# Moving the transfers of the score maxima from SyncE to ScalarE, and gathering the later layers' loads into one block

### What does this kernel compute?

```python
mod = silu(c) @ W_ada + b_ada                    # shifts, scales, gates
h = modulate(norm(x), shift_msa, scale_msa)
q, k, v = split(h @ W_qkv + b_qkv)               # layers 1 and 3 also norm q and k by head
attn = softmax(einsum('blhd,bmhd->bhlm', q * scale, k))
x = x + gate_msa * (einsum('bhlm,bmhd->blhd', attn, v) @ W_proj + b_proj)
h = modulate(norm(x), shift_mlp, scale_mlp)
x = x + gate_mlp * (gelu(h @ W_fc1 + b_fc1) @ W_fc2 + b_fc2)
```

### What was edited?

The DMA of the maxima is issued by ScalarE right behind its copy, with a wait for that copy and, for the late part of a tile done in two parts, for the exponentials' matmuls of the early part. SyncE no longer has max_rows in its list. The loads of layers 1 and 2 go out in one block behind the last placing of layer 0's query or key rows. The planner's costs follow: ScalarE's part of max_rows is 0.45 in place of 0.28, SyncE's part of 0.7 is gone, the landing is 2.6 in place of 1.9. So the orders of all engines are computed anew.

```diff
@@ -168,7 +168,7 @@
     "turn_k": (("PE", 0.3), ("DVE", 0.45)), "spread_d": (("PE", 0.25), ("DVE", 0.68)), "spread_a": (("PE", 0.25), ("ACT", 0.6)),
     "max": (("PE", 0.23), ("DVE", 0.66)), "max_early": (("PE", 0.18), ("DVE", 0.52)),
     "max_late": (("PE", 0.23), ("DVE", 0.66)), "max_split": (("DVE", 0.36),),
-    "max_rows": (("PE", 0.15), ("ACT", 0.28), ("SP", 0.7)),
+    "max_rows": (("PE", 0.15), ("ACT", 0.45)),
     "exp": (("PE", 0.25), ("ACT", 0.57)), "pv": (("PE", 1.1),), "pv_early": (("PE", 0.85),), "pv_late": (("PE", 0.4),),
     "out_copy": (("ACT", 0.6),), "turn_out": (("PE", 0.47), ("DVE", 0.65)),
     "turn_early": (("PE", 0.47), ("DVE", 0.3)), "turn_late": (("PE", 0.47), ("DVE", 1.2)),
@@ -180,7 +180,7 @@
     "fc2_a": (("PE", 0.78),), "fc2": (("PE", 0.52), ("DVE", 0.35)), "add": (("DVE", 0.35),),
     "load": (("SP", 3.8),),
 }
-LANDS = {"load": 12.0, "max_rows": 1.9, "rows_q": 2.2, "rows_k": 2.2}
+LANDS = {"load": 12.0, "max_rows": 2.6, "rows_q": 2.2, "rows_k": 2.2}
 INPUTS_AT = {("var", 0, 0, 0): 4.5, ("mods", 0, 0): 5.5, ("qkv", 0, 0): 6.5, ("var", 0, 1, 0): 8.4, ("var", 0, 2, 0): 8.4,
              ("var", 0, 3, 0): 8.4, ("mods", 0, 1): 12.0, ("gate", 0, 0): 12.0, ("gate", 0, 1): 12.0}
 
@@ -330,7 +330,7 @@
                 put(split, *[last(s) for s in scores], following(f"maxima{t}{part}{hh}", (rows, "PE")))
                 put(rows, last(split), following(f"moved{part}{hh}", last(rows)))
                 if part == LATE and t < PARTED[l]:
-                    also(last(rows), *[(s, "PE") for s in early_exps(l, t, hh)])
+                    also(last(rows), *[(s, "ACT") for s in early_exps(l, t, hh)])
             for g in range(NG):
                 pv = (weighted(t, part, l), l, t, g)
                 rows = ("max_rows", l, t, part, g * G // HALF)
@@ -367,8 +367,11 @@
             before[d].append(part)
     rank = {}
 
+    def last_of_rows(part):
+        return (part[0], "ACT") if part[0][0] == "max_rows" else None
+
     def gap(part, n):
-        return LANDS.get(part[0][0], 0.0) if part[1] == "SP" else HOP if n[1] != part[1] else 0.0
+        return LANDS.get(part[0][0], 0.0) if part[1] == "SP" or part == last_of_rows(part) else HOP if n[1] != part[1] else 0.0
 
     def way(part):
         stack = [part]
@@ -741,8 +744,6 @@
             sp.wait_ge(keys_cleared, FIRST_CLEARS)
             minus_rows(0)
 
-            later_loads = {(0, SOON): [(load_ada, 1)], (1, SOON): [(load_qkv, 1)], (0, LATE): [(load_rest, 1), (load_ada, 2)],
-                           (1, LATE): [(load_qkv, 2)], (2, LATE): [(load_rest, 2)]}
             for step in order["SP"]:
                 kind, l = step[0:2]
                 if step == ("rows_k", 1, 0):
@@ -762,18 +763,12 @@
                     for i in range(SPLIT):
                         sp.dma_start(flat_rows(k_rows[l % 2], t)[i * SPLIT * HD:(i + 1) * SPLIT * HD],
                                      k_flat[:, keyed.index(step) % 2]).then_inc(k_placed[t], 16)
-                if kind == "max_rows":
-                    t, part, hh = step[2:]
-                    sp.wait_ge(act_read, use(ACT_BANK, *step) + 1)
-                    if part == LATE and t < PARTED[l]:
-                        sp.wait_ge(key_psum, max(use(KEY_BANKS, *s) for s in early_exps(l, t, hh)) + 1)
-                    sp.dma_start(q_rows[MROW:KROWS, t, hh * HALF:(hh + 1) * HALF],
-                                 mx_moving[:, part, hh]).then_inc(max_moved[part][hh], 16)
-                if kind == "max_rows" and l == 0 and step[4] == NH2 - 1:
+                if step == [s for s in order["SP"] if s[0] in ("rows_q", "rows_k") and s[1] == 0][-1]:
                     sp.wait_ge(tails_cleared, LAYERS - 1)
-                    load = later_loads.get(step[2:4])
-                    for part, m in load or []:
-                        part(m)
+                    for m in range(1, LAST):
+                        load_ada(m)
+                        load_qkv(m)
+                        load_rest(m)
                 if kind == "load":
                     sp.wait_ge(mlp_psum, max(no("fc2", 0, t, 0) for t in range(NT)) + 1)
                     sp.wait_ge(mods_psum, max(no("mods", 0, i) for i in range(2)) + 1)
@@ -1034,6 +1029,11 @@
                         act.wait_ge(max_moved[part][hh], moved(*step[1:]) - 16)
                     act.wait_ge(max_rows, no(*step) + 1)
                     act.activation(mx_moving[:, part, hh], ps16[0:2 * HALF, ACTB, 0:P], ACT.Copy).then_inc(act_read, 1)
+                    act.wait_ge(act_read, use(ACT_BANK, *step) + 1)
+                    if part == LATE and t < PARTED[l]:
+                        act.wait_ge(key_psum, max(use(KEY_BANKS, *s) for s in early_exps(l, t, hh)) + 1)
+                    act.dma_start(q_rows[MROW:KROWS, t, hh * HALF:(hh + 1) * HALF],
+                                  mx_moving[:, part, hh]).then_inc(max_moved[part][hh], 16)
                 if kind == "exp":
                     n = no(*step)
                     bank = use(KEY_BANKS, *step)
```

### What does the profiler show before the change?

The page is one execution under the profiler, slowest core; times in us unless marked ns, Lnnn a source line. Parts: engine busy times, 40 slices in busy tenths (PEclk is TensorE's granted clock), DMA queues, the critical chain, the costliest instruction groups (busy, mean ns, idle before and its releaser), DMA issues.

```text
span 486.2 us, 11344 instructions; the slowest of 8 cores (478.1 to 486.2 us)
## 1 busy us (share of the span) xinstructions
PE 419.0 (86%) x4323; PEld 296.4 (61%) x4323; DVE 316.0 (65%) x854; ACT 252.1 (52%) x583; POOL 82.1 (17%) x102
## 2 busy tenths in 40 slices
PE   6769999999968699889987988969999997878665
PEld 3337656876746466567754744658787874736333
DVE  7684887675367668787548657885767554683531
ACT  6423767456734554557842744535667752425232
POOL 2343000005535520000101000000003600200200
PEclk8975999798998988999999997989999999997999
DMA  6122140600120600000030101000000110000000
GB/s 155 54 57 70 29 138 2 226 2 5 30 85 2 184 15 17 2 2 2 8 94 15 30 21 38 2 2 1 2 2 2 29 57 2 28 0 3 0 2 6
DMA packets 11787, 17.29 MB, mean 36 GB/s; under 512 B 2060, under 2 KB 10553, under 8 KB 11586
## 3 DMA queue, kind: packets, MB, share of 16 engines
q1 hardware_dynamic: 11735, 16.58, 11.7%
HBM read 8.64 MB, written 0.07 MB: 18 GB/s over the span
## 4 chain that ended last, share of the span: by engine, by line
PE 63%; DVE 16%; ACT 9%; issue 6%; DMA 2%; SPq 2%; POOL 1%; ACTq 0%; DVEq 0%; POOLq 0%
PE ps L903 10%; PE ps L886 8%; PE ps L828 8%; PE ps L866 8%; PE ps L829 8%; PE ps L966 6%; DVE mx L1218 6%; PE ps L810 3%; DVE hid L1335 3%; ACT probs L1045 3%; PE ps L979 2%; PE ps L982 2%; PE ps L913 1%; DMA k_rows<-k_flat 1%; DMA q_rows<-mx_moving 1%
## 5 line engine op out<-in xcount | busy, mean ns | idle before, releaser
L1218 DVE TENSOR_REDUCE mx<-ps 128x2 f32<-128x512 f32 (+3 forms) x212 | 137.2, 676 | 29.6 <-PE ps L866 27.6
L1045 ACT ACTIVATE probs<-ps 128x512 f32<-128x512 f32 x208 | 115.0, 590 | 56.0 <-PE ps L886 53.1
L866 PE MATMUL ps<-k_rows,q_rows 128*128 128x256 bf16 (+4 forms) x320 | 79.8, 329 | 11.5 <-DVE mx L1218 6.9
L886 PE MATMUL ps<-q_rows,k_rows 128*128 128x128 bf16 x832 | 76.3, 230 | 7.9 <-DMA q_rows<-mx_moving 3.7
L886 PEld LDWEIGHTS ps<-q_rows,k_rows 128*128 128x128 bf16 x832 | 58.5, 103 | 30.2 <-ACT probs L1045 11.2
L1456 POOL TENSOR_TENSOR rstd<-mv,half 128x1 f32<-128x1 f32 x29 | 16.0, 550 | 287.9 <-DVE mv L1282 235.4
L903 PE MATMUL ps<-probs,v_unit 128*32 128x128 f32 x1664 | 63.3, 283 | 1.3 <-ACT probs L1045 1.0
L1335 DVE SCALAR_TENSOR_TENSOR hid<-hid,hid_x 128x640 f32<-128x640 f32 x50 | 40.8, 821 | 22.4 <-ACT hid L1097 17.0
L810 PE MATMUL ps<-identb 128*128 128x512 bf16 x112 | 36.5, 415 | 19.1 <-DVE mx L1218 6.2
L828 PE MATMUL ps<-hT,main 128*128 128x128 f32 x250 | 50.5, 284 | 1.2 <-ACT hid L1097 0.5
L903 PEld LDWEIGHTS ps<-probs,v_unit 128*32 128x32 f32 x1664 | 42.1, 112 | 14.8 <-issue 7.0
(11 more groups left out here) (173 smaller groups left out, 521.7 us busy)
## 6 DMA issues: line engine op xcount, KB each, us to landing
q_rows<-q_flat SPq DMA_DIRECT2D x39, 108.0 KB
k_rows<-k_flat SPq DMA_DIRECT2D x30, 108.0 KB
main<-in_main SPq DMA_DIRECT2D x1, 2666.0 KB, 9.3
main<-in_main SPq DMA_DIRECT2D x3, 720.0 KB, 6.2
ada<-in_ada SPq DMA_DIRECT2D x3, 432.0 KB
main<-in_main SPq DMA_DIRECT2D x4, 216.0 KB
q_rows<-mx_moving SPq DMA_DIRECT2D x40, 4.0 KB
ada<-in_ada SPq DMA_DIRECT2D x1, 288.0 KB
```

Source lines behind the costliest of these rows:

```text
L866: last = pe.matmul(bank[:, i * width:(i + 1) * width], q_rows[0:rows, t, first_head + i], k_rows[l % 2][0:rows, kts[0]:kts[-1] + 1, first_ ...
L886: last = pe.matmul(bank[:, i * P:(i + 1) * P], k_rows[l % 2][:, kt, g * G + i], q_rows[:, t, g * G + i], start=True, stop=True)
L1045: act.activation(flat(probs[:, n % RING]), ps[:, KEYB + bank % 2], ACT.Exp).then_inc(key_read, 1)
L1218: dve.tensor_reduce(mx[:, t, part, first_head:first_head + count], scores, AX.X, ALU.max).then_inc(max_read, 1)
```

### How fast was the old version?

| | before |
|---|---|
| time, median of 3 runs | 489.81 us (487.06 to 489.9) |
| the profiled execution: time, span of its slowest core | 487.94 us, 486.2 us |
| TensorE busy | 419.0 us (86%) |
| VectorE busy | 316.0 us (65%) |
| ScalarE busy | 252.1 us (52%) |
| chain that ended last | TensorE 63%, VectorE 16%, ScalarE 9%, issue 6%, DMA 2%, SyncE's queue 2% |
| largest load (2666 KB) issue to landing | 9.3 us |

### What happened to the run time?

The edit cost 3.2% of the run time.

The changed kernel is slower: 1.0318 times the time of before, with a 95% interval of 1.0275 to 1.0361. Two of its four executions took 505.0 and 504.22 us, against a median of 489.86 us before; the other two (517.86 and 527.05 us) are left out of the ratio, since in each the cores of one die ran at a lower granted clock than those of the other (0.88 against 0.93 and 0.84 against 0.93).

A forecast was written before the change was run, and what follows sets the result against it. It took TensorE to hold 63% of the chain that ended last, VectorE 16% and ScalarE 9%. Terms: 489.8 + 4.8 - 3.7 + 1 = 491.9, called 491.5 us, no change, range 481 to 503 us.

The forecast's parts named there:

- 28 us on ScalarE, of which 0.17 reaches the end, 4.8 us: 40 issues moved to ScalarE take 0.7 us each, 28 us; at ScalarE's average 0.17 per microsecond, 4.8 us reaches the end.
- -3.7 us, the transfer at 162.8 us freed of SyncE's line: Maxima transfer behind two key-row issues and the last layer's weights took 5.9 us; TensorE's 3.7 us wait counted as gain.
- The block of loads: +1 us, mostly hidden: Loads gathered at about 38 us, beside the first maxima: a transfer among them may take 4 us longer, mostly hidden, +1 us.
- The new order, which I can't sum: New planner costs redo every engine's static order; given no size, it only widens the range both ways.
- The strongest way to end slower: half of the 28 us reach the end, 504 us: ScalarE's 28 us fall where exponentials pace TensorE and half reach the end, about 504 us; no chance of its own given.

### Why was the prediction wrong?

It forecast 491.5 us and no change, within 481 to 503 us; the kernel takes 505 us, 3.2% above before.

**The main cause.** ScalarE is held by each of the 40 issues, which costs 11.0 us alone and 6.6 us of the some 15 us in the changed kernel. From the start of its copy to its next step it takes at least 0.95 us, where it was 0.15 us at best; in the mean it is 1.48 us, where it was 1.00 us. With the issue moved to ScalarE alone, in the order of before and with each group of loads held back until a transfer has landed, the kernel took 500.1 us against 489.1 us. With SyncE issuing as before, but ScalarE made to stand as long at the same 40 places, it took 500.5 us. So the hold is the cause of the issue's price; the other queue and later landings make no difference that these runs can see. It is the largest of three parts, though less than half of the whole: the block of loads and the new order are the others.

**The parts in the changed kernel.** With the new order of steps alone the kernel was 0.74% slower (493.4 us). With the issue on ScalarE added it was 2.09% slower (500.18 us). With the loads in one block as well it is 3.18% slower. So the order costs 0.7%, the issue 1.3% (1.0209/1.0074 = 1.013) and the block 1.1%, about 3.6, 6.6 and 5 us; the last two are good to some 3 us each. Each alone in the order of before, the issue costs 11.0 and the block 7.4 us. The three alone sum up to 22 us, more than the 15 us of the whole, so they overlap. For the block the traces show some of it: TensorE's wait among the loads is 6.5 us in the mean with the block alone, and 3.8 us in the changed kernel. Where the rest overlaps was not measured.

**Where the sum went wrong.** Its terms were 4.8 us for the issue, 3.7 us gained from SyncE's line, 1 us for the block and nothing for the order: 2.1 us in all (491.9 us, which the forecast rounds to 491.5), where about 15 were measured. The issue and the gain together were put at 1.1 us and came to 6.6, the block at 1 and came to about 5, the order at 0 and came to 3.6.

**"28 us on ScalarE, of which 0.17 reaches the end, 4.8 us": the mechanism right, the size too small.** The guess that the issue takes as long on ScalarE as on SyncE was right (621 and 616 ns). Where ScalarE's next step is ready the hold is 0.83 and not 0.7 us, 33 us for 40, since before the change ScalarE started such a step before the copy's 0.25 us were over. The next steps came 18 us later in sum (40 times 0.45 us) with the issue alone moved, as ScalarE often had to wait there anyway. The share was too small: 11.0/28 = 0.39 of the 28 us in the order of before, 6.6/28 = 0.24 in the new one, even with whatever was gained on SyncE's line taken off. The 0.17 was ScalarE's average over the whole kernel, its layers of matmul and gelu as well. But an exponential follows directly on 23 of the 40 copies of maxima, where TensorE takes turns with ScalarE on two PSUM banks. On the eight cores TensorE's weight loads of that pass waited 18.4 us for exponentials with the hold, and 11.4 us without.

**"-3.7 us, the transfer at 162.8 us freed of SyncE's line": the step that failed first.** It took a wait of 3.7 us for the price of standing behind other issues. But ScalarE's copy had ended at 162.43 us and SyncE issued at 162.76 us, so the line cost 0.33 us (0.14 to 0.55 us on the eight cores), and over all 320 transfers 0.17 us in the mean, where it is 0.03 us when ScalarE issues. The 5.9 us are from issue to landing, beside the last layer's weights, and that way did not get shorter: 4.7 us in the mean before, 4.8 us with the issue alone moved, 5.3 us in the changed kernel. The 3.7 us were also those of one core; the mean wait was 2.4 us. With the issue alone moved it was 2.3 us, so nothing was gained. In the changed kernel it is 1.4 us. In the new order there was more line to be freed of: with SyncE issuing, the transfer stood 2.1 to 2.3 us in it and TensorE waited 3.5 us, against 1.6 us with ScalarE issuing and the loads apart. That gain is contained in the 6.6 us.

**"The block of loads: +1 us, mostly hidden": the same wait not seen at its new place.** The block cost 7.4 us alone and about 5 us in the changed kernel. A maxima transfer among the loads took 8.43 us, and TensorE, which goes through its list in order, waited 4.69 us for it. So "may take 4 us longer" was near, and "mostly hidden" failed. The danger had been read off the trace before: 5.9 us for a transfer beside the last layer's weights, with a wait of 3.7 us behind it. It was counted as a gain at that place, and not as the price at the new one.

**"The new order, which I can't sum": left at zero, and measured 3.6 us slower.** Up to about 1 us of it may be SyncE's line, as TensorE's wait for the transfer beside the last layer's weights was 3.5 us in that run where it had been 2.4 us.

**"The strongest way to end slower: half of the 28 us reach the end, 504 us".** The time came out near it, but by other terms: about a quarter of the 28 us, with the block and the order added. That the two numbers meet is luck.

One page of the Trainium skill bears on this: "DMA: Bandwidth & Descriptors", section "Issuing engines are not separate DMA queues", says that transfers started by different engines run on the same 16 DMA engines and interleave. The traces agree: amid the block of loads a maxima transfer took 10.48 us when SyncE issued it and 8.43 us when ScalarE did. The same section says that issuing from several engines saves the sequencer's time, usually small beside the transfer. Here that time was moved and not saved: SyncE waited for ScalarE's copy at 35 of its 40 issues before, so it had the 0.6 us to spare, and ScalarE often had not.

### What carries over to other kernels?

A DMA issue takes the time of the engine that issues it, though the profile does not count it as busy: here 0.6 us for the issue, and 0.8 us with the wait for the copy, wherever the next step was ready. Take it to an engine that stands idle at that place, and price it by what comes next on that engine, not by the engine's average share of the chain. Before large loads are gathered into one block, look which small transfers on the critical path will fly beside them: another queue did not protect them here. Before a wait is put down to a queue's line, subtract the end of the step that made the data from the start of the issue: here that gave 0.3 us, while the transfer itself took 5.9 us. And in an experiment that moves an issue, keep the order in which small and large transfers leave, or the run measures a stall of its own.

### What had not been expected

One 4 KB transfer that left together with a 2666 KB load, on another queue, cost TensorE 8.15 us in one wait (7.0 to 8.8 us on the eight cores). It happened in the changed kernel with its loads spread again, which took 510.3 us; with each group of loads held back until the landing of a transfer it took 500.18 us. In the profiled executions of the two the last residual sum started at 500.1 and 492.6 us, averaged over the cores, 7.4 us apart, which is about the size of the stall.

TensorE's instructions themselves took longer when ScalarE was held. Averaged over the eight cores, the span grew from 483.1 to 493.9 us in the kernel with the hold alone, and TensorE's busy time from 416.8 to 422.7 us with the same 4323 matmuls. The mean granted clock fell from 0.938 to 0.931, that is, more of the time was spent at 1.2 in place of 2.4 GHz. So 5.9 of the 10.8 us show as slower work and 4.9 us as more idle time. Whether the idle pieces brought the clock down was not tested.
